# Attention, output projection and low-rank expert layer on eight cores: rings of four key pieces for exponentials and transposed weights, V matmuls at the end of a slot

### Which function is being tuned?

```python
# hidden 4 x 2048 x 4096, 32 heads of 128, 8 key/value heads, chunks of 16
q, k, v = heads(x @ wq.T), heads(x @ wk.T), heads(x @ wv.T)
q, k = rope(q), rope(k)                       # x * cos + rotate_half(x) * sin
scores = einsum('bhqd,bhkd->bhqk', q, repeat(k, 4)) / sqrt(128)
chunk_max = causal(scores).reshape(..., n_chunks, 16).max(-1)
chunk_mask = any_of(top_k(chunk_max, 8))
allowed = causal & (repeat(chunk_mask, 16) | k_pos < 128 | k_pos > q_pos - 128)
out = softmax(where(allowed, scores, NEG)) @ repeat(v, 4)
x = layernorm(x + out @ wo.T)
s = x @ Wr.T                                  # 64 experts, the best 16
G = scatter(softmax(top_k(s, 16)))
x = layernorm(x + 2 * einsum((x @ A) * G, B))
```

### What does the change do?

- E and PT become rings of four buffers of 1,024 keys. A step of more than 1,024 keys takes two of them; each piece has its own transpose, which waits for the mask of that piece (the last piece of a step also for the mask of its nearest tile), and its own semaphore. The exponential of a piece waits for the transpose of the piece four before, and a transpose for the V matmuls of the step that held the piece four before.
- The V matmuls of step n - 2 move from the middle of slot n to its end; reciprocal and scaling of step n - 3 now stand in slot n, the reciprocal ahead of the mask and the scaling right behind the exponential. Two buffers take the scaled result.
- Three query buffers instead of four. The rotary tables no longer lie in SBUF whole: the core's own positions are kept, the other half is loaded by quarter (256 positions) into two buffers when a K projection needs it.
- Loads for the output projection at the end of attention are issued in every second slot, and its partial sums start at slot 243, not 241.

```diff
@@ module level @@
+PIECE_STEP = [n for n in range(NSTEP) for w in _halves(_unit(n))]
+
+
+NEAR_LAST = [FIRST_ROPES.index((q, "K", 1)) for q in range(4)] + [
+    ROPES[j] for j, (kind, g, x, b) in enumerate(JOBS) if kind == "K"]
+
+
+def _near(kind, g, x):
+
+    return x if g < 2 else 4 * (g - 1) + x
 
 
...
 
-PART_FROM = 241
+PART_FROM = 243
@@ _allocate @@
         t.Q = [sb(f"Q{j}", [128, OWN], BF16) for j in range(2)]
         with contextlib.ExitStack() as a:
             t.wq1a = a.enter_context(nc.sbuf_tensor("wq1a", [128, 16 * 128], BF16))
-        t.Q += [sb(f"Q{j}", [128, OWN], BF16) for j in range(2, 4)]
-        t.cosb = sb("cosb", [HD, S], F32)
-        t.sinb = sb("sinb", [HD, S], F32)
+        t.Q += [sb("Q2", [128, OWN], BF16)]
+        t.OT = sb("OT", [128, NUNIT, 128], BF16)
+
+        t.tab = sb("tab", [HD, 2, 6, 256], F32)
         with contextlib.ExitStack() as a:
             t.wq0 = a.enter_context(nc.sbuf_tensor("wq0", [128, 32 * 128], BF16))
             t.wk1 = a.enter_context(nc.sbuf_tensor("wk1", [128, 32 * 128], BF16))
-        t.E = [sb("E0", [128, 2048], BF16), sb("E1", [128, 1024], BF16)]
-        t.PT = [sb("PT0", [128, 16, 128], BF16), sb("PT1", [128, 8, 128], BF16)]
-        t.Osb = sb("Osb", [128, OWN], BF16)
-        t.OT = sb("OT", [128, NUNIT, 128], BF16)
+        t.E = [sb(f"E{j}", [128, 1024], BF16) for j in range(4)]
+        t.PT = [sb(f"PT{j}", [128, 8, 128], BF16) for j in range(4)]
+        t.Osb = [sb(f"Osb{j}", [128, OWN], BF16) for j in range(2)]
         t.kb = sb("kb", [128, 512], BF16)
         t.m1 = sb("m1", [128, 512], F32)
@@ pe_scores, pe_output @@
 def pe_scores(te, t, s, n):
     i, h = _unit(n), n // NUNIT
-    q = t.Q[h % 4][:, i * 128:(i + 1) * 128]
+    q = t.Q[h % 3][:, i * 128:(i + 1) * 128]
...
 
 def pe_output(te, t, s, n):
     i, h = _unit(n), n // NUNIT
-    te.wait_ge(s[f"pt_in{n % 2}"], 16 * (n // 2 + 1))
     if n % 32 == 0 and n > 0:
         te.wait_ge(s["v_ev"], 4 * (h // 4))
         te.wait_ge(s["ones"], 2)
     if n > 1:
         te.wait_ge(s["o_ev"], n - 1)
     for kt in range(2 * (i + 1)):
-        ins = te.matmul(t.po[n % 2][:, 0:129], t.PT[n % 2][:, kt, :],
+        k = HALF[n] + kt // 8
+        if kt % 8 == 0:
+            te.wait_ge(s[f"pt_in{k % 4}"], 16 * (k // 4 + 1))
+        ins = te.matmul(t.po[n % 2][:, 0:129], t.PT[k % 4][:, kt % 8, :],
                         t.V[(h // 4) % 2][:, kt, 0:129], start=(kt == 0), stop=(kt == 2 * i + 1))
     ins.then_inc(s["av_mm"], 1)
 
@@ pe_program @@
             next(feed)
         for m in range(PART_FEED[n][0]):
             next(part)
-        if 2 <= n < NSTEP + 2:
-            pe_output(te, t, s, n - 2)
         for m in range(FEED[n][1]):
             next(feed)
         for m in range(PART_FEED[n][1]):
             next(part)
+        if 2 <= n < NSTEP + 2:
+            pe_output(te, t, s, n - 2)
@@ tables and rope @@
 
-def _own_tokens(table, hf):
-    return table[:].rearrange("p (b c) -> p b c", c=256)[:, 4 * hf:4 * hf + 4, 128:256]
+def _table(t, trig, kind, g, x):
+
+    if kind == "Q":
+        return t.tab[:, trig, 2 + 2 * x:4 + 2 * x, :].rearrange("p a b -> p (a b)")
+    near = _near(kind, g, x) % 2
+    both = t.tab[:, trig, near:3 + x:2 + x - near, :]
+    return both.rearrange("p k (b c) -> p b k c", c=128)
+
+
+def _tiles(kind, a):
+
+    return a if kind == "Q" else a.rearrange("p (b k c) -> p b k c", k=2, c=128)
 
 
 def dve_rope(v, t, s, r, kind, g, x, bank, early):
+    out = t.K[g % 2][:, x * 512:(x + 1) * 512] if kind == "K" else t.Q[g % 3][:, x * 512:(x + 1) * 512]
+    bk = _tiles(kind, bank[:])
     if kind == "K":
-        out, bk, m1, kb = t.K[g % 2][:, x * 512:(x + 1) * 512], bank[:], t.m1[:], t.kb[:]
-        cs, sn = t.cosb[:, x * 512:(x + 1) * 512], t.sinb[:, x * 512:(x + 1) * 512]
-    else:
-        shape = lambda a: a[:].rearrange("p (b c) -> p b c", c=128)
-        out, bk, m1, kb = t.Q[g % 4][:, x * 512:(x + 1) * 512], shape(bank), t.m1[:], shape(t.kb)
-        cs, sn = _own_tokens(t.cosb, x), _own_tokens(t.sinb, x)
+        load = _near(kind, g, x)
+        v.wait_ge(s[f"near_in{load % 2}"], 16 * (load // 2 + 1))
     if early:
         v.wait_ge(s["kb_ok"], r + 1)
         if r:
             v.wait_ge(s["rope_ok"], r)
-        v.tensor_tensor(t.m1[:] if kind == "K" else shape(t.m1), kb, cs, ALU.mult).then_inc(s["m1_ok"], 1)
+        v.tensor_tensor(_tiles(kind, t.m1[:]), _tiles(kind, t.kb[:]), _table(t, 0, kind, g, x),
+                        ALU.mult).then_inc(s["m1_ok"], 1)
     v.wait_ge(s["rot_mm"], r + 1)
-    v.tensor_tensor(bk, bk, sn, ALU.mult).then_inc(s["m2_ok"], 1)
+    v.tensor_tensor(bk, bk, _table(t, 1, kind, g, x), ALU.mult).then_inc(s["m2_ok"], 1)
     v.wait_ge(s["m1_ok"], r + 1)
     v.wait_ge(s["m2_ok"], r + 1)
     if kind == "K" and g >= 2 and x == 0:
         v.wait_ge(s["s_mm"], HALF[32 * (g - 1)])
-    if kind == "Q" and g >= 4:
-        v.wait_ge(s["s_mm"], HALF[8 * (g - 3)])
-    v.tensor_tensor(out, bank[:], m1, ALU.add).then_inc(s["rope_ok"], 1)
+    if kind == "Q" and g >= 3:
+        v.wait_ge(s["s_mm"], HALF[8 * (g - 2)])
+    v.tensor_tensor(out, bank[:], t.m1[:], ALU.add).then_inc(s["rope_ok"], 1)
 
 
 def dve_choose(v, t, s, n):
@@ dve_mask, dve_program @@
 
 def dve_mask(v, t, s, n):
     i = _unit(n)
-    e = t.E[n % 2]
     v.wait_ge(s["m01_ok"], MASKED[n + 1])
     for kt0, nt in _mids(i):
         v.wait_ge(s["exp_ok"], HALF[n] + 1 if kt0 + nt <= 8 else HALF[n + 1])
-        part = e[:, kt0 * 128:(kt0 + nt) * 128].rearrange("p (c k) -> p c k", k=16)
+        e = t.E[(HALF[n] + kt0 // 8) % 4]
+        part = e[:, 0:nt * 128].rearrange("p (c k) -> p c k", k=16)
         v.tensor_tensor(part, part, t.M01[:, kt0 * 8:(kt0 + nt) * 8].to_broadcast([128, nt * 8, 16]),
                         ALU.mult).then_inc(s["p_ok"], 1)
 
@@ -668,6 +690,8 @@
             dve_choose(v, t, s, n)
         for j in _jobs_at(ROT_AT, n, 0, "KQ"):
             dve_rope(v, t, s, ROPES[j], *JOBS[j][0:3], t.pp[j % 2], False)
+        if 3 <= n < NSTEP + 3:
+            dve_inverse(v, t, s, n - 3)
         if n < NSTEP and _unit(n):
             dve_mask(v, t, s, n)
         if n == 8:
@@ -676,8 +700,6 @@
             v.memset(t.V[1][:, :, 128:129], 1.0).then_inc(s["ones"], 1)
         for j in _jobs_at(ROT_AT, n, 1, "KQ"):
             dve_rope(v, t, s, ROPES[j], *JOBS[j][0:3], t.pp[j % 2], False)
-        if 2 <= n < NSTEP + 2:
-            dve_inverse(v, t, s, n - 2)
     v.wait_ge(s["o_ev"], NSTEP)
     _arrive(v, s, 1)
 
@@ act_exp, act_output, act_program @@
 def act_exp(sc, t, s, n):
     i = _unit(n)
     sc.wait_ge(s["ngm_ok"], n + 1)
-    if n >= 2:
-        sc.wait_ge(s[f"pt_in{n % 2}"], 16 * (n // 2))
-    for a, width in enumerate(_halves(i)):
-        sc.activation(t.E[n % 2][:, a * 1024:a * 1024 + width], t.pS[(HALF[n] + a) % 2][:, 0:width], AF.Exp,
+    for b, width in enumerate(_halves(i)):
+        k = HALF[n] + b
+        if k >= 4:
+            sc.wait_ge(s[f"pt_in{k % 4}"], 16 * (k // 4))
+        sc.activation(t.E[k % 4][:, 0:width], t.pS[k % 2][:, 0:width], AF.Exp,
                       bias=t.ngm[n % 2][:, 0:1], scale=SCALE).then_inc(s["exp_ok"], 1)
 
 
 def act_output(sc, t, s, n):
     i, hh = _unit(n), n // NUNIT
     sc.wait_ge(s["rz_ok"], n + 1)
-    if n % 8 == 0 and hh:
-        sc.wait_ge(s["ot_tr"], 16 * hh)
-    sc.activation(t.Osb[:, i * 128:(i + 1) * 128], t.po[n % 2][:, 0:128], AF.Copy,
+    if n % 8 == 0 and hh > 1:
+        sc.wait_ge(s["ot_tr"], 16 * (hh - 1))
+    sc.activation(t.Osb[hh % 2][:, i * 128:(i + 1) * 128], t.po[n % 2][:, 0:128], AF.Copy,
                   scale=t.rz[n % 2][:, 0:1]).then_inc(s["o_ev"], 1)
 
 
@@ -830,12 +853,12 @@
             act_partial(sc, t, s, u)
         if n < NSTEP:
             act_exp(sc, t, s, n)
+        if 3 <= n < NSTEP + 3:
+            act_output(sc, t, s, n - 3)
         for j in _jobs_at(JOB_END, n, 1, "KVQ"):
             act_projected(sc, t, s, j)
         for u in [u for u in range(NUNIT) if PART_END[u] == (n, 1)]:
             act_partial(sc, t, s, u)
-        if 2 <= n < NSTEP + 2:
-            act_output(sc, t, s, n - 2)
     sc.wait_ge(s["o_ev"], NSTEP)
     _arrive(sc, s, 1)
 
@@ pool_m1, pool_program @@
     if r:
         gp.wait_ge(s["rope_ok"], r)
     if kind == "K":
-        gp.tensor_tensor(t.m1[:], t.kb[:], t.cosb[:, x * 512:(x + 1) * 512], ALU.mult).then_inc(s["m1_ok"], 1)
-    else:
-        shape = lambda a: a[:].rearrange("p (b c) -> p b c", c=128)
-        gp.tensor_tensor(shape(t.m1), shape(t.kb), _own_tokens(t.cosb, x), ALU.mult).then_inc(s["m1_ok"], 1)
+        load = _near(kind, g, x)
+        gp.wait_ge(s[f"near_in{load % 2}"], 16 * (load // 2 + 1))
+    gp.tensor_tensor(_tiles(kind, t.m1[:]), _tiles(kind, t.kb[:]), _table(t, 0, kind, g, x),
+                     ALU.mult).then_inc(s["m1_ok"], 1)
 
 
 def pool_program(gp, t, s):
@@ -990,9 +1014,9 @@
             free = JOB_END[BLOCK_END[RING[place - 2]]][0] + 1 if place >= 2 else 0
```

(68 more changed lines are left out.)

### What did one profiled run look like?

How to read it: one execution, slowest core, us unless ns; L and a number is a source line. 1 busy time by engine, 2 the same in 40 slices (tenths; PEclk the granted TensorE clock), 3 DMA queues, 4 the chain that set the end, 5 groups by cost and what they waited for, 6 DMA issues and landing times.

```text
span 2362.6 us, 41619 instructions; the slowest of 8 cores (2330.6 to 2362.6 us)
## 1 busy us (share of the span) xinstructions
PE 1985.3 (84%) x14138; PEld 1122.7 (48%) x14368; DVE 1167.8 (49%) x2269; ACT 660.9 (28%) x920; POOL 643.6 (27%) x1073
## 2 busy tenths in 40 slices
PE   3888877987888888898887899576999999876996
PEld 2444743564564464474474474243444444443543
DVE  0136665666656656665665666664000002444286
ACT  0013332332333333332332333232000000656222
POOL 3004344434434434444433434322000000000000
PEclk9999999999999999998999999788999999998998
DMA  9966678767778678777868858766644444782273
GB/s 168 168 102 96 106 110 119 109 111 109 106 115 120 109 107 119 114 115 113 118 101 112 120 82 124 149 166 135 121 82 76 72 77 89 255 310 109 75 289 151
DMA packets 412479, 297.05 MB, mean 126 GB/s; under 512 B 372720, under 2 KB 372720, under 8 KB 401264
## 3 DMA queue, kind: packets, MB, share of 16 engines
q0 software_dynamic: 37616, 117.98, 34.8%
q1 hardware_dynamic: 374656, 176.40, 32.3%
HBM read 291.70 MB, written 53.48 MB: 146 GB/s over the span
## 4 chain that ended last, share of the span: by engine, by line
PE 42%; DMA 24%; DVE 16%; issue 8%; ACT 7%; POOL 1%; DVEq 1%; SPq 0%; another core or an unknown queue 0%; ACTq 0%; POOLq 0%
DMA PT<-E 20%; PE pb L498 14%; DVE Cm L626 5%; PE pp L395 5%; ACT E L806 5%; PE pb L560 4%; DVE E L656 4%; PE po L459 3%; PE pp L386 3%; PE ph L538 2%; PE ps L356 2%; DMA X<-xk 2%; PE pS L440 2%; PE pp L390 2%; PE pp L417 1%
## 5 line engine op out<-in xcount | busy, mean ns | idle before, releaser
L806 ACT ACTIVATE E<-pS,ngm 128x1024 bf16<-128x1024 f32 (+3 forms) x384 | 332.0, 898 | 554.3 <-DVE ngm L634 327.0
L395 PE MATMUL pp<-X,wb 128*128 128x512 bf16 x1920 | 480.8, 391 | 0.3 <-issue 0.2
L656 DVE TENSOR_TENSOR E<-E,M 128x1024 bf16<-128x1024 bf16 (+1 forms) x320 | 303.3, 973 | 356.6 <-ACT E L806 356.6
L626 DVE TENSOR_REDUCE Cm<-pS 128x64 f32<-128x1024 f32 (+3 forms) x384 | 353.8, 946 | 48.8 <-PE pS L443 23.3
L498 PE MATMUL pb<-wo,OTr 128*128 128x512 bf16 x1536 | 340.6, 382 | 18.3 <-DMA wo<-wop 12.3
L459 PE MATMUL po<-V,PT 128*128 128x129 bf16 x2304 | 189.5, 231 | 167.1 <-DMA PT<-E 166.2
L395 PEld LDWEIGHTS pp<-X,wb 128*128 128x128 bf16 x1920 | 182.8, 101 | 188.3 <-issue 25.1
L459 PEld LDWEIGHTS po<-V,PT 128*128 128x128 bf16 x2304 | 159.0, 103 | 228.1 <-issue 196.9
L498 PEld LDWEIGHTS pb<-wo,OTr 128*128 128x128 bf16 x1568 | 154.1, 98 | 204.4 <-issue 24.5
L386 PE MATMUL pp<-wb,X 128*128 128x128 bf16 x3584 | 228.8, 223 | 0.4
L950 POOL TENSOR_TENSOR wm<-trib,M 128x128 bf16<-128x128 bf16 x224 | 88.4, 395 | 502.7 <-DVE M L638 502.4
(11 more groups left out here) (109 smaller groups left out, 1950.5 us busy)
## 6 DMA issues: line engine op xcount, KB each, us to landing
wb<-wall POOLq DMA_DIRECT2D x172, 256.0 KB, 5.3
wo<-wop POOLq DMA_DIRECT2D x32, 1024.0 KB, 9.5
X<-xk POOLq DMA_DIRECT2D x32, 512.0 KB, 79.8
xz<-xo SPq DMA_DIRECT2D x8, 2048.0 KB, 8.8
x1scr<-xz SPq DMA_DIRECT2D x6, 2048.0 KB, 10.3
Y<-x1scr SPq DMA_DIRECT2D x6, 2048.0 KB, 12.7
y<-Y SPq DMA_DIRECT2D x6, 2048.0 KB, 6.5
abscr<-ap POOLq DMA_DIRECT2D x32, 256.0 KB, 6.4
```

Of the source, the lines that this page charges most:

```text
L395: ins = te.matmul(bank[:], wq[:, at * 128:(at + 1) * 128], _own(t, x, ch), start=(ch == 0), stop=(ch == 31))
L626: v.tensor_reduce(t.Cm[:, a * 64:a * 64 + width // 16], t.pS[(HALF[n] + a) % 2][:, 0:width].rearrange("p (c k) -> p c k", k=16), AX.X, ALU ...
L656: v.tensor_tensor(part, part, t.M01[:, kt0 * 8:(kt0 + nt) * 8].to_broadcast([128, nt * 8, 16]), ALU.mult).then_inc(s["p_ok"], 1)
L806: sc.activation(t.E[n % 2][:, a * 1024:a * 1024 + width], t.pS[(HALF[n] + a) % 2][:, 0:width], AF.Exp, bias=t.ngm[n % 2][:, 0:1], scale=SC ...
```

### How fast was the old version?

| | |
|---|---|
| Time, three runs | 2360.63, 2392.4, 2450.85 us (median 2392.4) |
| Profiled execution | 2364.22 us; span of the slowest core 2362.6 us, cores from 2330.6 us |
| Busy share of the span | PE 84%, VectorE 49%, ScalarE 28%, GpSimd 27% |
| 178 to 1490 us (slots with projections) | PE busy 1117.71 of 1312 us, VectorE 843.95, ScalarE 434.25, GpSimd 557.87; DMA share 0.74; granted clock 0.95 |
| 1490 to 1705 us (last slots, end of attention) | PE busy 154.46 of 215 us, VectorE 87.02; DMA share 0.71; granted clock 0.87 |
| 1705 to 2362 us (output projection, norms, expert layer) | PE busy 591.88 of 657 us; DMA share 0.48; granted clock 0.96 |

### What was predicted before the run?

TensorE, busiest in the attention slots, was taken to lose time mainly waiting for transposed weights and PSUM banks. From the profiled 2364 us, 119 us gained and 20 us charged leave 2265 us, range 2205 to 2345 us.

### What happened to the run time?

The kernel now needs 3.5% less time.

The changed kernel takes 2279.47 us (median of four runs, 2271.72 to 2331.94). Against the kernel before its ratio is 0.9649, 95% interval 0.9615 to 0.9683: 3.5% faster. The profiled execution took 2284.96 us, and the slowest core's span is 2283.4 us, 79 us less than the 2362.6 us of before.

A forecast was written before the change was run, and what follows sets the result against it.

The forecast's parts named there:

- The two belong together.: Attention slots: exponentials wait for E's earlier transposes (ScalarE 227.2 us), delaying mask, next transpose and V matmuls; the change cuts both ends.
- Two thirds of 140.8 us: V matmuls' wait for transposed weights, 178 to 1490 us: two thirds of 140.8 us, 94 us, would be gained.
- an average wait of 2.2 us beside half a slot of 2.8 us: V matmuls at slot end: each transpose gets half a slot more, 2.8 us, where a wait averages 2.2 us.
- A third of 45.7 us: Score matmuls' wait for exponentials to free a PSUM bank, 178 to 1490 us: 15 us of 45.7 would be gained.
- 10 us: Stretch up to 1705 us, where the largest V wait is 14.6 us: 10 us would be gained.
- 20 us: Charge for 128 added transposes and 22 table loads on the same queue, with DMA engines already busy 74%.
- the strongest way to a slower kernel: Transpose queue: 128 more issues at 1.39 us each in line, half exposed, no wait shrinking: about 2450 us; slower 0.07.
- 119 us gained: Attention's total gain: 94 us from V matmuls, 15 us from scores, 10 us in the stretch up to 1705 us.
- The reciprocal one slot later: Attention slots: keeps ScalarE from waiting for the reciprocal ahead of the next exponential; no separate size given.

### Why the prediction held, and which of its terms were mis-sized

**The main cause.** Forecast was 2265 us, in a range of 2205 to 2345, and the kernel took 2279.5 us. It is faster because the attention slots tolerate late transposes better: on the slowest core they shrank from 1448 to 1370 us, of which TensorE's waits for the transposed weights (tile PT, 166.2 to 116.2 us) and for PSUM banks (62.7 to 54.3 us) are 58 us. Over attention, first before, then after:

```profile
PE po L459 <- DMA PT<-E: 166.2, 68, 14.6
PE pS L440 <- ACT E L806: 62.7, 64, 4.2
```

```profile
PE po L472 <- DMA PT<-E: 116.2, 49, 11.6
PE pS L451 <- ACT E L829: 54.3, 57, 3.0
```

This takes both parts of the change at once. With the later V matmuls and their later scaling but the old buffers the kernel took 2338.0 us (ratio 0.9952 to the kernel before); with the rings and the later scaling but the V matmuls in mid-slot 2353.0 us (0.9958), and with the rings alone, V matmuls and scaling in their old places, 2317 to 2340 us (0.9892). Rings and later V matmuls together have 0.9649. What else the change did (tables by quarter, three query buffers, loads at the end) is in all of these, so by itself it does not bring the 3.5%.

| | V matmuls wait for PT | scores wait for a bank | ScalarE waits for PT | attention, us |
|---|---|---|---|---|
| before | 166.2 | 62.7 | 227.2 | 1448 |
| later V matmuls and scaling, old buffers | 114.0 | 108.2 | 353.4 | 1422 |
| rings alone, V matmuls and scaling in the old places (core 5) | 131.5 | 62.5 | 35.6 | 1396 |
| rings and later scaling, V matmuls in mid-slot | 164.2 | 47.2 | 43.4 | 1429 |
| both (the change) | 116.2 | 54.3 | 56.5 | 1370 |
| both, conversions of expert weights out of the slots | 60.2 | 64.8 | 19.7 | 1295 |

Waits are of the slowest core, and those of the rings alone of core 5, where the kernel before has 159.0, 65.9, 218.7 and 1435 us.

Read down the first column: placing the V matmuls late takes about 50 us from their wait, with or without rings. The rings alone take 27 us from it (159.0 to 131.5), and nothing where the scaling is late too (164.2). Read down the second: placing the V matmuls late without rings hands 45 us of the 52 us gained to the scores, because PT and E are held half a slot longer. The rings pay for that (108.2 to 54.3 us), and this is most of their worth in the change. It is not that ScalarE's shorter wait for PT is time by itself: with the rings and the V matmuls in mid-slot ScalarE was freed of about 184 us of it, and the kernel gained 1.1%, or 0.4% with the later scaling.

**"The two belong together."** The forecast held that V matmuls and exponentials delay each other through the buffers, and that the change cuts at both ends. Right, and more than was said: it added the two ends as if each brought its share, and the runs show that either without the other brings between 0.4 and 1.1%, where both bring 3.5%.

**"Two thirds of 140.8 us" from the V matmuls.** In the slots with projections the V matmuls waited 140.8 us for transposes, and the forecast took two thirds of that (94 us) as gained. This is the step that failed in size: the wait fell to 93.8 us, by 47 us, a third. It rested on an average wait of 2.2 us beside half a slot of 2.8 us. But waits aren't all near the average: 42 of the 64 were left, they average 2.2 us as before, and the longest is 11.6 us where it was 6.5. The chain of waits of the changed kernel shows one of those that remain (start us, length us, what):

```profile
844.81 1.19 SPq L1123
846.11 0.56 SPq L1064
846.86 10.91 DMA PT<-E
857.90 0.40 PE po L472 x4
```

A piece of four tiles, issued at 846.86 us, lands 10.9 us later, twice the middle value; the four V matmuls that need it have stood 3.4 us. Ahead of it on SyncE's queue are a finished head's transpose, two other pieces and a 256 KB store, and beside it run weight loads and one conversion of expert weights on GpSimd's. With all 64 of these conversions moved from the slots to the output projection, the V matmuls' wait fell to 60.2 us and the time to 2237.7 us, so it is traffic beside the transposes that keeps about half of what remains. With the finished head's transpose behind the weights' it was 85.5 us. The Trainium skill, "DMA: Bandwidth & Descriptors", section "Queues, rings and completion order", says that each DMA engine takes turns, packet by packet, between the queues that have work for it; the run fits that, in that taking transfers from one queue let another's land in 4.5 us and not 5.3; the turns themselves no run here shows.

**"A third of 45.7 us" from the scores' wait for a PSUM bank.** Forecast were 15 us. Mis-sized too: 4.9 us came (45.7 to 40.8).

**"10 us" from the end of attention.** Mis-sized as well: the V matmuls' wait after the projections was 25.4 us and is 22.4 us, and the scores' was 17.0 and is 13.5.

**"20 us" for the added transposes and loads.** The forecast charged these to SyncE's queue. There is no row that shows such a price, and no run isolates it. The wait that the forecast feared, a second piece held up by V matmuls at the end of a slot, is small (SyncE's queue in the slots, 178 to 1410 us):

```profile
SPq L1122 <- PE po L472: 8.7, 8, 3.5
```

So what the forecast named as the strongest way to a slower kernel, 128 more issues in line behind the V matmuls and about 2450 us, did not happen.

**What made up for it.** Predicted were 119 us gained and 20 us lost, 99 in all; 85 us came by the time, 79 by the spans, with only 58 us of waits in it. Of the rest, 17 us are that TensorE was busy for less time in attention, 1193.7 and not 1210.8 us, with the same matmuls to do (136 fewer of them are in the records of before, so the difference is no smaller), and about 3 us lie between waits. Attention before and after (PE, PEld, VectorE, ScalarE, GpSimd busy; granted clock, DMA share, GB/s):

```profile
178.60:1626.80 1448.20, 1210.82 (x9898) 743.78 (x10044) 925.87 (x1853) 480.93 (x757) 598.83 (x986) 0.94 0.74 114
174.50:1544.30 1369.80, 1193.74 (x10034) 735.86 (x10032) 925.00 (x1853) 457.14 (x756) 597.64 (x986) 0.95 0.90 124
```

In the slots with projections the granted clock was 0.97, and 0.95 before. With the conversions taken out as well, the kernel that waited least, TensorE was busy for 1168.8 us of attention at a granted clock of 0.97. The forecast had no such term, and no run isolates it. So the range held because the mechanism was right, but that the total came within 15 us of the forecast is in part luck: the gains were about half of what was forecast, the loss did not show, and a term that nobody had put in gave 17 us.

**The reciprocal one slot later.** The forecast counted it in favour, since ScalarE no longer waits for it ahead of the next exponential. ScalarE's wait for it went from 351.8 to 0.3 us in attention. But with the rings and the V matmuls in mid-slot, the kernel with the later reciprocal had 0.9958 and the one with the old order 0.9892: there it brought nothing. What it cost the forecast did not have: SyncE's queue, which issues all transposes in order, now stands 114.3 us of attention for the scaling of a head's last step, and the head's transpose goes out right ahead of the weights' (before, the queue's wait for the scaling was 0.5 us). Whether the later reciprocal helps with the V matmuls at the end of the slot, where the change has it, no run tests.

**What stays open.** Whether the finished head's transpose, which stands ahead of that slot's weights, costs time: with it behind them the V matmuls' wait fell from 116.2 to 85.5 us and attention ended 21 us earlier (median over the cores), but the ratio was 0.9637 beside 0.9649, inside the intervals. And why the time of the packets of SyncE's queue grew by 35%, for 12% more bytes, is not shown.

### What carries over to other kernels?

When an engine waits for a transfer, look at both ends of the buffer: consuming it later gives the transfer time, but holds the buffer longer, and the wait turns up at the producer unless the ring is deepened with it. Judge such a pair together, because each half alone can measure as next to nothing. And before adding buffers to ride out late transfers, ask what other traffic makes them late, and whether it can run in a stage that isn't short of DMA: moving 64 conversions brought the kernel before the same 3.5%.

### What did the runs show of the hardware that was not expected?

The share of the DMA engines is no measure of how near they are to full. In a 20 us stretch of the changed kernel (840 to 860 us) the two queues' shares add up to over 100%:

```profile
q1 hardware_dynamic: 5833, 1.45, 61.2%
q0 software_dynamic: 506, 1.29, 54.3%
```

So the times of packets overlap, and may hold waiting as well as moving. Over the slots with projections the share rose from 0.74 to 0.92 while the rate rose only from 110 to 122 GB/s; and without the conversions in the slots it was 0.82, at 116 GB/s and in less time. A high share says that transfers overlap; what they cost was shown only by taking some of them away.
